# Attention over query tiles: the second of three passes reversed, from the heaviest tile to the lightest

**Profile.** The page is one execution under the profiler, slowest core; times in us unless marked ns, Lnnn a source line. Parts: engine busy times, 40 slices in busy tenths (PEclk is TensorE's granted clock), DMA queues, the critical chain, the costliest instruction groups (busy, mean ns, idle before and its releaser), DMA issues. The chain is left out here.

```text
span 2987.9 us, 46799 instructions; the slowest of 8 cores (2932.7 to 2987.9 us)
## 1 busy us (share of the span) xinstructions
PE 2572.5 (86%) x13265; PEld 1229.9 (41%) x13504; DVE 1948.7 (65%) x3052; ACT 1786.9 (60%) x3051; POOL 717.2 (24%) x1186
## 2 busy tenths in 40 slices
PE   4899899999997998888898878997898658888876
PEld 2444444444443433333343334554454324444443
DVE  4488477777772447767777856654664357787664
ACT  5523244444443666556564257995798446799991
POOL 0000100000000331121111124333432255554323
PEclk9999999999998999989899989998999879999998
DMA  5556698788743563462635458979977789999876
GB/s 162 140 183 225 187 291 236 232 229 228 223 130 102 167 184 111 130 161 88 176 112 169 148 164 182 174 172 166 164 160 157 178 156 198 193 201 190 190 161 164
DMA packets 475325, 521.53 MB, mean 175 GB/s; under 512 B 340657, under 2 KB 382002, under 8 KB 455490
## 3 DMA queue, kind: packets, MB, share of 16 engines
q1 hardware_dynamic: 392338, 243.69, 34.9%
q0 software_dynamic: 82736, 274.84, 34.7%
HBM read 367.43 MB, written 102.76 MB: 157 GB/s over the span
## 5 line engine op out<-in xcount | busy, mean ns | idle before, releaser
L1582 ACT ACTIVATE eb<-psE 128x1024 bf16<-128x1024 f32 (+7 forms) x768 | 588.8, 774 | 235.7 <-PE psE L1498 229.4
L642 PE MATMUL psP<-xn,pw 128*128 128x512 bf16 x2509 | 552.4, 380 | 9.5 <-PEq L287 6.8
L910 PE MATMUL psU<-uxq,upw 128*128 128x512 bf16 x2002 | 486.6, 395 | 29.5 <-DMA uxq<-xq_h 19.7
L1526 PE MATMUL psD<-dn,aK 128*128 128x512 fp8e4 x1600 | 424.1, 388 | 23.5 <-DMA aK<-K_h 23.5
L642 PEld LDWEIGHTS psP<-xn,pw 128*128 128x128 bf16 x2560 | 251.0, 98 | 310.5 <-issue 10.0
L910 PEld LDWEIGHTS psU<-uxq,upw 128*128 128x128 fp8e4 x2048 | 205.8, 101 | 336.3 <-issue 140.1
L1591 ACT ACTIVATE P<-eb,R 128x128 bf16<-128x128 bf16 (+15 forms) x256 | 304.9, 1192 | 6.3 <-DVE eb L1636 4.3
L1494 PE MATMUL psE<-kg,qb 128*128 128x512 bf16 (+3 forms) x899 | 258.8, 348 | 57.0 <-ACT eb L1582 40.9
L1547 PE MATMUL psD<-wo,attO 128*128 128x512 bf16 x976 | 274.8, 385 | 36.8 <-DVE ogt L1676 22.1
L666 ACT COPY Xs<-psP 64x512 f32<-64x512 f32 x160 | 93.1, 582 | 284.6 <-DVE qkst L700 200.5
L1511 PE MATMUL psA<-vg,PT 128*128 128x129 bf16 x1632 | 189.5, 224 | 54.0 <-DMA PT<-P 53.8
(11 more groups left out here) (178 smaller groups left out, 4218.9 us busy)
## 6 DMA issues: line engine op xcount, KB each, us to landing
wst<-wffn POOLq DMA_DIRECT2D x32, 1024.0 KB, 7.2
w<-wffn SPq DMA_DIRECT2D x32, 1024.0 KB, 8.3
wsm<-wffn SPq DMA_DIRECT2D x32, 1024.0 KB, 8.1
upw<-w_h SPq DMA_DIRECT2D x128, 256.0 KB, 3.4
uw<-wffn POOLq DMA_DIRECT2D x128, 256.0 KB, 3.8
aK<-K_h POOLq DMA_DIRECT2D x29, 1024.0 KB, 7.9
pw<-wkq POOLq DMA_DIRECT2D x20, 1024.0 KB, 15.1
xt<-x SPq DMA_DIRECT2D x16, 1024.0 KB, 4.9
```

The costliest lines, as they stand in the source:

```text
L642: op = e.matmul(psP[n % NP][:, :], wst[u % 3][:, ec, (i // 4) * 128:(i // 4 + 1) * 128], xn[:, ec, (i % 4) * 512:(i % 4 + 1) * 512], start ...
L910: op = e.matmul(psU[n % 3][:, :], upw[n % 4][:, f, :], xq[:, f, :], start=(f == 0), stop=(f == 15))
L1526: op = e.matmul(psD[n % 2][:, :], K2[v % 2][:, k, :], un[f"dn{eh}{k // 16}"][:, k % 16, :], start=(k == 0), stop=(k == 31))
L1582: e.activation(eb[c][t % (4 - c)][:, b * 128:(b + nb) * 128], psE[c][:, 0:nb * 128], AF.Exp, scale=ISQ, accum_out=Za[:, a:a + 1]).then_inc ...
```

**Starting point.**

| | us |
|---|---|
| median of 3 runs | 2959.39 (2958.53 to 3162.56) |
| profiled execution, time | 2989.46 |
| its span, slowest core (0) | 2987.9 |
| spans of the 8 cores | 2932.7 to 2987.9 |
| TensorE (PE) matmul busy | 2572.5 (86%) |
| VectorE (DVE) busy | 1948.7 (65%) |
| ScalarE (ACT) busy | 1786.9 (60%) |
| GpSimd (POOL) busy | 717.2 (24%) |
| mean granted TensorE clock, core 0 | 0.954 |

**Computes.**

```python
xn = _layernorm(x, axis=-1)
# attention: 16 query heads, 4 key/value heads, each query and key in two halves (a = 0, 1) of 128
energy = jnp.einsum('bqhad,bkhad->bahqk', qd, kd)
energy = jnp.where(causal, NEG, energy)
scores = softmax(energy / sqrt(D))
diff = scores[:, 0] - lam * scores[:, 1]
diff = softmax(jnp.where(causal, NEG, diff))
att = jnp.einsum('bhqv,bvhd->bqhd', diff, v)
att = att * rsqrt(mean(att * att) + EPS) * rms_w * (1 - LAM_INIT)
s = att.reshape(b, s, E) @ Wo
# feed-forward: Hadamard transform, 8-bit activations, ternary weights, squared relu
g = silu(ffn(xn, w_up, w_down))
return x + s * g
```

**Change tried.** The list of tiles gives the second pass with qt from 15 down to 0. Three places follow it: the load of queries for blocks 4 to 7 takes its columns in reverse, the store of the second pass's heads uses the reversed row, and the reload of a row's heads waits for the stores of both passes' tiles (qt and 31 - qt), where before the second's implied the first's. Step numbers at which loads are issued, buffers and the number of instructions of each kind stay.

```diff
-        tiles = ([(4 * gr + hh, qt) for gr in range(2) for qt in range(16) for hh in range(4)]
+        tiles = ([(hh, r) for r in range(16) for hh in range(4)]
+                 + [(4 + hh, 15 - r) for r in range(16) for hh in range(4)]
                  + [(8 + hh, qt) for qt in range(16) for hh in range(8)])
...
                     if b < 8:
-                        nc_, col, at = 2, 8 * (b // 4) + 2 * j, 512 * (b % 4)
+                        nc_, col, at = 2, 8 * (b // 4) + 2 * j, 512 * (b if b < 4 else 7 - b)
...
                 def store_att(m):
-                    gr, qt = place(m)
+                    gr, r = place(m)
+                    qt = 15 - r if gr == 1 else r
...
-                    m = 16 + qt
-                    e.wait_ge(ast[m % 2], 16 * (m // 2 + 1))
+                    for m in (qt, 31 - qt):
+                        e.wait_ge(ast[m % 2], 16 * (m // 2 + 1))
```

**Outcome.** The edit hardly moved the run time (-0.41%).

Over 20 runs on each side the changed kernel takes 0.9959 of the time of the kernel before, with a 95% interval of 0.9942 to 0.9977: about 12 us less, where 25 us (2959.39 to 2934 us, a ratio of 0.991) were forecast. The way was right, the size a little under half of it. In some executions the cores of one die ran at a lower clock and took longer; the ratios compare only the others, and of the first experiment's profile only the undisturbed cores 0 to 3 are read.

The account below looks back on a forecast made before the run. The prediction took TensorE to bound heavy tiles, and light tiles to leave it waiting on crowded DMA engines. Its terms, 20 + 8 - 3 = 25 us saved, gave 2934 us, range 2905 to 2968.

Parts of the forecast that it names:

- the second drop: Step 128, 16-block to 1-block tiles, 2357 to 2477 us: light now follows light, 8 us gained from the transpose wait.
- the first drop: Step 64, 16-block to 1-block tiles, 2037 to 2137 us: of 30 idle us about 10 remain, 20 us gained.
- What bounds the stage, and where: Attention stretch, 1757 to 2920 us: TensorE bounds heavy tiles; in light ones transposes and bulk loads crowd DMA and TensorE waits.
- The slices of the down projection: Their waits (22.8 us) move from heavy to light tiles, where loads have no more slack than now; counted as nothing.
- The reload of stored heads: The first reload now waits for a tile stored only just before it; 3 us lost.
- The strongest way to the other side: Joined light stretch, some 70 tiles, limited by DMA throughout; slice loads, stores and transposes cost another 20 us: 2980 us.

Follow-up runs that it names:

- the first experiment: Kernel before, all passes rising, with only the first two output-weight loads moved from steps 65 and 67 to steps 100 and 104; ratio 1.0031 (0.9989 to 1.0072).

**Why the way was right and the gain half the forecast.**

The kernel became 0.41% faster (ratio 0.9959, 0.9942 to 0.9977), about 12 us, because TensorE waits less for the transposed P at the two places where 16-block tiles were followed by 1-block tiles. By the mean of the 8 cores those waits fell from 48.9 to 25.2 us over the attention stage, which became 16.1 us shorter. With a second pass in the order 0 to 3 and then 15 down to 4, which removes only the second drop, its wait went from 11.9 to 0.0 us, the first's stayed at 15.4 us, and the kernel took 0.9946 of the time (0.9927 to 0.9965). So the second drop is shown as a place of the gain, and a shorter wait for P as the means. The first drop's part is read from the waits (18.8 to 7.4 us in tiles 60 to 96) and from the rest of the stage's length, about 6 us; by the times of the two kernels it can't be told from nothing. The gain is under half of the forecast mainly because the first drop, counted at 20 us, took away only 11.4 us of waits, and because waits for slices, counted at nothing, took 4.5 us back.

Point by point:

- **What bounds the stage, and where** (TensorE where tiles are heavy, waits for DMA where they are light): right. Tiles 0 to 60 take 258.0 us before and 257.8 after; all of the difference lies between tiles 60 and 144.
- **The first drop, forecast 20 us saved, 10 of 30 idle us left**: this is the step that was mis-sized. The waits for P in tiles 60 to 96 fell from 18.8 to 7.4 us, 11.4 us. Two faults made the 20. The 29.7 us of waits came from the slowest core of one execution; the mean of the eight was 18.8 us, so over a third of them was that core's bad luck. And the sum took the heavy tiles to have DMA time to spare for the output weights' loads, because the DMA engines' share was 0.77 there, and put these loads at steps 69 to 96; the kernel issues the first two at steps 65 and 67, beside four loads of queries (66 to 69) and slices (64 and 68), among tiles of 16 blocks. There was not enough time for this burst: the transposes of tiles 63 to 66 took 15.8 us to land (mean of 8 cores, up to 32.2 us on one), and 6.1 us with the two output loads some ten steps later. That move took the 7.4 us to 0.1 and the kernel to 0.9925 of the time before (0.9893 to 0.9957).
- **The second drop, forecast 8 us saved**: right in kind, and low. The waits for P in tiles 128 to 144 went from 11.9 to 0.1 us. Before, the transpose of tile 127, the last of 16 blocks, landed 21.9 us after its issue (mean of 8 cores), and TensorE wanted it about three steps of the light tiles later, at 3.8 us a step; in the new order tile 127 has one block and landed after 7.1 us.
- **The slices of the down projection, counted at nothing**: missed. A slice is a load of 1 MB into one of two buffers, and the last eight are used for one block of matmuls only. In the old order half of these blocks fell on tiles of 15 and 16 key blocks, in the new one all fall on tiles of 1 to 4; the waits rose from 25.0 to 29.5 us, with single waits up to 11.1 us where 6.8 us was the longest on any core before. They are on the path: with the slices loaded one step earlier in the new order the waits fell to 14.4 us and the kernel to 0.9834 (0.9808 to 0.9860), though part of this came from shorter waits for P in tiles 60 to 96 (7.4 to 2.9 us). The same edit in the old order gave 0.9925 (0.9895 to 0.9954) with 5.8 us left. By the stage's length the new order is worth 20.0 us with early slices and 16.1 us without. That agrees with the 4.5 us of waits given back here, though it is a difference of four single executions.
- **The reload of stored heads, forecast 3 us lost**: not seen. TensorE's waits for these heads went from 6.3 to 5.2 us, so no run shows the 3 us.
- **The strongest way to the other side** (the joined light stretch limited by DMA throughout, 20 us lost): it didn't happen. On the slowest core tiles 96 to 128 of the new order have a DMA share of 0.78 and tiles 128 to 144 one of 0.75; only in tiles 144 to 160 is it 1.06, about as before (1.09 on the slowest core then). The only wait that grew by more than 2.3 us is that for the slices.

By the measured terms the sum is 11.4 + 11.8 - 4.5 - 2.3 (waits for ScalarE, which rose from 60.9 to 63.2 us) = 16.4 us, beside 16.1 us measured as the stage's length and 12 us (7 to 17) as the kernel's time.

It is not the drop alone that makes the wait at step 64, nor the loads alone. The four cases, in us of waits for P in tiles 60 to 96 (the loads moved to steps 106 and 110 in the old order, to 74 and 78 in the new):

| | output loads at steps 65, 67 | moved away |
|---|---|---|
| drop at step 64 (old order) | 18.8 | 8.7 |
| no drop (new order) | 7.4 | 0.1 |

The parts nearly add up: 0.1 + 7.3 for the loads + 8.6 for the drop = 16.0 us beside 18.8. In the old order, though, the moved loads made waits anew where they were put: 12.7 us at steps 100 and 104 (ratio 1.0031, 0.9989 to 1.0072) and 7.3 us at steps 106 and 110 (1.0015, 0.9997 to 1.0033). Why they made none at steps 74 and 78 of the new order stays open; the tiles are longer there, and the loads stand further from those of slices.

Transposes issued by SyncE suffered here from loads issued by GpSimd: those of tiles 63 to 66 landed after 15.8 us with the output weights' loads beside them and after 6.1 us without. By the Trainium skill, page "DMA: Bandwidth & Descriptors", section "Issuing engines are not separate DMA queues", DMAs end up on the same 16 engines and interleave, whichever engine started them. The landing times agree with it.

**What to carry to other kernels.**

Where work of unequal size runs through a deep pipeline with loads at fixed steps, look at the jumps in size: the transfers of the last large items are still on their way when the small ones come, whose short steps leave less time to hide them (here 21.9 us to land, with steps of 3.8 us). Turning every other pass round removes the jump without more work, but it moves other transfers among the small items. A mean DMA share of 0.77 doesn't say that a burst fits: look at the landing time of the transfer that the bottleneck waits for. And size a wait by the mean over the cores, not by the slowest core of one execution, and ask of each buffer with little slack whether its consumers now come faster.

**What the hardware showed that was not expected.**

A stall costs TensorE more than its own length. In the old order with the slices one step earlier, tiles 112 to 128 took 91.0 us in place of 114.2 us, by the mean of the 8 cores: 23.2 us less. The waits for slices there fell by 16.9 us (17.1 to 0.2) and all waits by 15.9 us; the other 7.3 us are TensorE's busy time (93.8 to 86.5 us for the same matmuls), as the mean granted clock rose from 0.93 to 1.00. In the new order the same edit raised the clock in tiles 112 to 128 from 0.89 to 0.97 and took 3.4 us off TensorE's busy time there (42.7 to 39.3 us). Every clock record in the traces of the kernels before and after is either 1.0 or 0.5 of full speed (2.4 or 1.2 GHz), so a granted clock below 1.00 in a stretch is a mixture of the two, and the stretches with low values here are those that hold the long waits.

A burst of loads holds up the issue of transposes as well. On core 0 of the changed kernel, the instructions on SyncE that issued the two transposes between 2028 and 2050 us lasted 9.1 and 21.3 us; with the output weights' loads ten steps later, the median of thirteen was 2.0 us and the longest 6.0 us.
